# Pair sums of the third layer made by matmul with a 0/1 matrix, in groups of 8 heads by halves of the experts

### What is the reference?

```python
x = x + _L1_ffn_ref(_layernorm(x, axis=-1), ...)
# _L1_ffn_ref, NUM_KEYS = 45, K_PER_HEAD = 8, N_HEADS = 8
h = act(jnp.einsum('btd,cd->btc', hidden_states, W_up) + b_up)      # act is silu
h = jnp.einsum('btc,pc->btp', h, W_down) + b_down
q = jnp.einsum('btp,rp->btr', h, W_q)
q = q.reshape(b, t, 2, N_HEADS, D_RETR // 2).transpose(2, 0, 1, 3, 4)
sim = jnp.einsum('pbthn,hkpn->pbthk', q, keys)
scores, idx = lax.top_k(sim, K_PER_HEAD)
sx, sy = (scores[0], scores[1])
ix, iy = (idx[0], idx[1])
all_scores = (sx[..., :, None] + sy[..., None, :]).reshape(b, t, N_HEADS, K_PER_HEAD * K_PER_HEAD)
all_indices = (ix[..., :, None] * NUM_KEYS + iy[..., None, :]).reshape(...)
sc, pk = lax.top_k(all_scores, K_PER_HEAD)
indices = jnp.take_along_axis(all_indices, pk, axis=-1)
de = down_embed[indices]
ue = up_embed[indices]
z = jnp.einsum('btd,bthkd->bthk', h, de)
z = act(z * jax.nn.softmax(sc, axis=-1))
out = jnp.einsum('bthk,bthkd->btd', z, ue)
```

### What was edited?

TensorE turns the sims of a tile (8 transposes) and multiplies them by a 0/1 matrix that has a one for each of the two keys of a pair: the pair sums then stand in PSUM, in a ring of three slots of 1024 columns. ScalarE takes Exp from the ring; VectorE compares the same sums with the threshold and multiplies by z in one pass; GpSimd multiplies the two products. The 2025 experts go in two halves, of 1024 and 1001, so there are 16 groups of 8 heads and 128 units. The sims, their transposes, z and the output share the ring. VectorE now copies the sims, z and the accumulated sum out of PSUM. The threshold is lowered by a rounding margin.

```diff
-        k.bank = [ctx.enter_context(nc.psum_tensor(f"bank{i}", [P, 512], F32)) for i in range(8)]
+        k.psum = ctx.enter_context(nc.psum_tensor("psum", [P, 4096], F32))
+        k.bank = [k.psum[:, 512 * i:512 * (i + 1)] for i in range(8)]
...
+K_HALF = ((0, 1024), (1024, K_E - 1024))
+K_GROUPS = 2 * NT
+K_UNITS = K_GROUPS * K_NH
+K_EARLY = 3
+
+
+def ring_places():
+
+    at = {}
+
+    def take(*job):
+        at[job] = len(at)
+
+    take("sim", 0)
+    take("simT", 0)
+    take("z", 0, 0)
+    take("z", 0, 1)
+    for h in range(K_EARLY):
+        take("s", h)
+    for g in range(K_GROUPS):
+        t, half = divmod(g, 2)
+        for h in range(K_EARLY, K_NH):
+            take("s", K_NH * g + h)
+        if t + 1 < NT:
+            if half == 0:
+                take("sim", t + 1)
+            else:
+                take("simT", t + 1)
+                take("z", t + 1, 0)
+                take("z", t + 1, 1)
+        if half == 1 and t:
+            take("out", t - 1)
+        if g + 1 < K_GROUPS:
+            for h in range(K_EARLY):
+                take("s", K_NH * (g + 1) + h)
+    take("out", NT - 1)
+    return at
+
+
 def l3(k):
...
+    pick = area(flat(k.ctx), 0, K_E)
+    NE = 8
+    et = area(k.WA, 0, NE, 1024)
+    zt = [area(k.WA, 8192, K_E), area(k.WB, 11008, K_E)]
+    ut = ([area(k.WB, 11008 + K_E * i, K_E) for i in (1, 2)] + [area(k.SC, K_E * i, K_E) for i in range(4)]
+          + [area(k.WB, K_E * i, K_E) for i in range(2)])
+    simT = area(k.SC, 8100, 2, K_NH, P)
+    sim = area(k.SC, 10148, 2, K_NH, NK2)
...
+    place = ring_places()
+    ring = [k.psum[:, 1024 * i:1024 * (i + 1)] for i in range(3)]
+    accP = k.psum[:, 3072:4096]
+
+    def slot(*job):
+        return ring[place[job] % 3]
+
+    def unit(u):
+        g, h = divmod(u, K_NH)
+        t, half = divmod(g, 2)
+        c0, cn = K_HALF[half]
+        return t, h, c0, cn
...
+            def wait_ring(*job):
+
+                if place[job] >= 3:
+                    pe.wait_ge(ring_used, place[job] - 2)
+
+            def sims(t):
+                wait_ring("sim", t)
                 for half in range(2):
-                    last = nc.tensor.matmul(bank[4 + 2 * (t % 2) + half][:, 0:360], privT[:, t * P:(t + 1) * P],
+                    last = nc.tensor.matmul(slot("sim", t)[:, half * 512:half * 512 + 360], privT[:, t * P:(t + 1) * P],
                                             G[:, half * 360:(half + 1) * 360], start=True, stop=True)
-                last.then_inc(sim_full, 1)
-            pe.wait_ge(sim_used, NT)
-            wait_weights(pe, k, "l3_embeds")
-
-            def z_scores(t):
-                for j, (c0, cn) in enumerate(ZC):
-                    u = 4 * t + j
-                    wait_slot(pe, zused, u, 2)
-                    nc.tensor.matmul(bank[4 + u % 2][:, 0:cn], privT[:, t * P:(t + 1) * P], v["down_e"][:, c0:c0 + cn],
-                                     start=True, stop=True).then_inc(zfull, 1)
-
-            def accumulate(i):
-
-                t, h = divmod(i, K_NH)
-                if h == 0 and t:
-                    pe.wait_ge(accT_ready, 4 * t)
-                pe.wait_ge(silu_done, i + 1)
+                last.then_inc(ring_full, 1)
+
+            def turn_sims(t):
+                wait_ring("simT", t)
+                pe.wait_ge(ring_used, place["sim", t] + 1)
+                for h in range(K_NH):
+                    last = nc.tensor.transpose(slot("simT", t)[0:NK2, h * P:(h + 1) * P], sim[:, t % 2, h, :], k.ident[:])
+                last.then_inc(ring_full, 1)
+
+            def z_scores(t, half):
+                wait_ring("z", t, half)
+                c0, cn = K_HALF[half]
+                for j in range(0, cn, 512):
+                    m = min(512, cn - j)
+                    last = nc.tensor.matmul(slot("z", t, half)[:, j:j + m], privT[:, t * P:(t + 1) * P],
+                                            v["down_e"][:, c0 + j:c0 + j + m], start=True, stop=True)
+                last.then_inc(ring_full, 1)
+
+            def scores(u):
+                t, h, c0, cn = unit(u)
+                pe.wait_ge(ring_used, place["simT", t] + 1)
+                wait_ring("s", u)
+                for j in range(0, cn, 512):
+                    m = min(512, cn - j)
+                    last = nc.tensor.matmul(slot("s", u)[:, j:j + m], simT[0:NK2, t % 2, h, :],
+                                            pick[0:NK2, c0 + j:c0 + j + m], start=True, stop=True)
+                last.then_inc(ring_full, 1)
+
+            def accumulate(u):
+                t, h, c0, cn = unit(u)
+                if h == 0 and u:
+                    pe.wait_ge(accT_ready, 2 * (u // K_NH))
+                pe.wait_ge(silu_done, u + 1)
+                for j in range(0, cn, P):
+                    m = min(P, cn - j)
+                    last = nc.tensor.matmul(accP[0:m, j:j + P], ut[h][:, c0 + j:c0 + j + m], k.ident[:],
+                                            start=(h == 0 and j % 512 == 0), stop=(h == K_NH - 1), skip_group_check=True)
+                last.then_inc(acc_done, 1)
+
+            def output(t):
+                wait_ring("out", t)
+                pe.wait_ge(accT_ready, 4 * (t + 1))
                 for c in range(K_CH):
                     m = min(P, K_E - c * P)
-                    last = nc.tensor.matmul(bank[c // 4][0:m, (c % 4) * P:(c % 4 + 1) * P], ut[i % NS][:, c * P:c * P + m],
-                                            k.ident[:], start=(h == 0 and c % 4 == 0), stop=(h == K_NH - 1),
-                                            skip_group_check=True)
-                last.then_inc(acc_done, 1)
-
-            def output(t):
-                pe.wait_ge(accT_ready, 4 * (t + 1))
-                wait_slot(pe, o_used, t, 1)
-                for c in range(K_CH):
-                    m = min(P, K_E - c * P)
-                    last = nc.tensor.matmul(bank[6][:, 0:D], accT[0:m, c, :], v["up_e"][0:m, c, :],
+                    last = nc.tensor.matmul(slot("out", t)[:, 0:D], accT[0:m, c, :], v["up_e"][0:m, c, :],
                                             start=(c == 0), stop=(c == K_CH - 1))
-                last.then_inc(o_full, 1)
-
-            z_scores(0)
-            z_scores(1)
-            for t in range(NT):
-                for h in range(K_NH):
-                    accumulate(t * K_NH + h)
-                if t + 2 < NT:
-                    z_scores(t + 2)
-                output(t)
+                last.then_inc(ring_full, 1)
+
+            sims(0)
+            turn_sims(0)
+            wait_weights(pe, k, "l3_embeds")
+            z_scores(0, 0)
+            z_scores(0, 1)
+            pe.wait_ge(pick_ready, 1)
+            for h in range(K_EARLY):
+                scores(h)
+            for g in range(K_GROUPS):
+                t, half = divmod(g, 2)
+                u, done = K_NH * g, K_NH * (g - 1)
+                for h in range(K_EARLY, K_NH):
+                    scores(u + h)
+                if g:
+                    accumulate(done)
+                    accumulate(done + 1)
+                if t + 1 < NT:
+                    if half == 0:
+                        sims(t + 1)
+                    else:
+                        turn_sims(t + 1)
+                        z_scores(t + 1, 0)
+                        z_scores(t + 1, 1)
+                if g:
+                    accumulate(done + 2)
+                    accumulate(done + 3)
+                if half == 1 and t:
+                    output(t - 1)
+                if g:
+                    accumulate(done + 4)
+                if g + 1 < K_GROUPS:
+                    for h in range(K_EARLY):
+                        scores(u + K_NH + h)
+                if g:
+                    for h in range(5, K_NH):
+                        accumulate(done + h)
+            for h in range(K_NH):
+                accumulate(K_UNITS - K_NH + h)
+            output(NT - 1)
...
+            def keep_turned(t):
+                wait_full("simT", t)
+                nc.vector.tensor_copy(simT[0:NK2, t % 2, :, :].rearrange("p h n -> p (h n)"),
+                                      slot("simT", t)[0:NK2, :]).then_inc(ring_used, 1)
+
+            def keep_z(t, half):
+                wait_full("z", t, half)
+                c0, cn = K_HALF[half]
+                nc.vector.tensor_copy(zt[t % 2][:, c0:c0 + cn], slot("z", t, half)[:, 0:cn]).then_inc(ring_used, 1)
...
+            def masked(u):
+
+                t, h, c0, cn = unit(u)
+                wait_slot(dve, acc_done, u, 2 * K_NH)
+                if h == 0:
+                    dve.wait_ge(ring_used, place["z", t, 1] + 1)
+                dve.wait_ge(exp_done, u + 1)
+                nc.vector.scalar_tensor_tensor(ut[h][:, c0:c0 + cn], slot("s", u)[:, 0:cn], thr[:, t, h:h + 1],
+                                               zt[t % 2][:, c0:c0 + cn], ALU.is_ge, ALU.mult).then_inc(ring_used, 1)
+
+            def turned(g):
+                t, half = divmod(g, 2)
```

(197 more changed lines are left out.)

### Where does the old version spend its time?

One profiled execution on the slowest core, in us unless ns is written; L12 is line 12 of the kernel. 1 busy time (PEld: TensorE's weight loads), 2 busy tenths in 40 slices (PEclk: granted clock), 3 DMA queues, 4 the chain that ended last, 5 costly groups with the idle time before them and its releaser, 6 DMA issues. The chain is left out here.

```text
span 2140.9 us, 25113 instructions
## 1 busy us (share of the span) xinstructions
PE 1745.9 (82%) x9243; PEld 1348.5 (63%) x9243; DVE 1434.4 (67%) x2505; ACT 954.0 (45%) x1527; POOL 810.7 (38%) x473
## 2 busy tenths in 40 slices
PE   6996989999987456856477687984999669999998
PEld 3664646666643446755466635663888549999998
DVE  3555657767612999999999625567445586666666
ACT  2432145555435366565566412222221145666564
POOL 3710000000003758646676122101554127666765
PEclk8996999999989678878788888995999869999999
DMA  3003100000010000000000040000000201111000
GB/s 113 1 1 133 35 12 1 0 1 1 0 60 0 0 1 1 1 1 1 1 1 1 1 187 1 1 0 0 1 1 1 101 21 55 45 50 45 26 1 21
DMA packets 16186, 49.28 MB, mean 23 GB/s; under 512 B 3640, under 2 KB 4544, under 8 KB 14016
## 3 DMA queue, kind: packets, MB, share of 16 engines
q1 hardware_dynamic: 16064, 47.68, 6.3%
HBM read 46.62 MB, written 1.05 MB: 22 GB/s over the span
## 5 line engine op out<-in xcount | busy, mean ns | idle before, releaser
L1277 POOL TENSOR_TENSOR WB_sb<-SC_sb 128x2025 f32<-128x2025 f32 x36 | 191.9, 5359 | 611.4 <-ACT SC_sb L1298 560.8
L2083 DVE SCALAR_TENSOR_TENSOR x_sb<-bank,SC_late_sb,x_sb 128x256 f32<-128x256 f32 x512 | 206.3, 476 | 128.8 <-PE bank L2014 128.8
L2119 POOL TENSOR_TENSOR l_a_lo_sb<-SC_late_sb,l_a_hi_sb 128x512 fp32r<-128x512 f32 x136 | 177.3, 1306 | 64.1 <-ACT SC_late_sb L2104 64.1
L1192 PE MATMUL bank<-ident_sb,WB_sb 128*128 128x128 f32 (+1 forms) x1152 | 142.0, 288 | 38.3 <-ACT WB_sb L1325 38.3
L1192 PEld LDWEIGHTS bank<-ident_sb,WB_sb 128*128 128x128 f32 (+1 forms) x1152 | 140.2, 203 | 40.3 <-ACT WB_sb L1325 40.1
L2014 PE MATMUL bank<-l_w_hi_sb,l_a_hi_sb 128*128 128x256 f32 x544 | 153.7, 282 | 1.1 <-DVE x_sb L2078 1.1
L2014 PE MATMUL bank<-l_w_hi_sb,l_a_lo_sb 128*128 128x256 f32 x544 | 153.9, 283 | 0.0
L2014 PE MATMUL bank<-l_w_lo_sb,l_a_hi_sb 128*128 128x256 f32 x544 | 153.9, 283 | 0.0
L1277 POOL TENSOR_TENSOR SC_sb<-SC_sb 128x2025 f32<-128x2025 f32 x21 | 114.0, 5449 | 82.3 <-PE bank L1192 82.3
L2099 ACT ACTIVATE SC_late_sb<-bank 128x512 f32<-128x512 f32 x136 | 80.2, 590 | 143.1 <-PE bank L2000 143.1
L1261 DVE SCALAR_TENSOR_TENSOR WB_sb<-WB_sb,l_thr_sb,WA_sb 128x2025 f32<-128x2025 f32 x36 | 130.9, 3637 | 9.7 <-ACT WA_sb L1319 9.7
(11 more groups left out here) (387 smaller groups left out, 4547.7 us busy)
## 6 DMA issues: line engine op xcount, KB each, us to landing
WA_late_sb<-experts SPq DMA_DIRECT2D x68, 256.0 KB, 2.7
WB_sb<-l_gu SPq DMA_DIRECT2D x1, 5632.0 KB, 20.3
WB_sb<-l_dn SPq DMA_DIRECT2D x1, 3072.0 KB, 27.1
ctx_sb<-ctx SPq DMA_DIRECT2D x2, 1024.0 KB, 4.9
WB_sb<-l_w SPq DMA_DIRECT2D x2, 1024.0 KB
WA_sb<-l_wq SPq DMA_DIRECT2D x1, 2048.0 KB, 12.0
WA_sb<-l_wo SPq DMA_DIRECT2D x1, 2048.0 KB, 17.9
WB_sb<-l_up_e SPq DMA_DIRECT2D x1, 2048.0 KB, 9.8
```

The costliest lines, as they stand in the source:

```text
L1192: last = nc.tensor.matmul(bank[c // 4][0:m, (c % 4) * P:(c % 4 + 1) * P], ut[i % NS][:, c * P:c * P + m], k.ident[:], start=(h == 0 and c ...
L1277: nc.gpsimd.tensor_tensor(ut[i % NS].rearrange("p (a b) -> p a b", b=K_NK), sim[:, t, h, :].unsqueeze(2).to_broadcast([P, K_NK, K_NK]), si ...
L2083: last = nc.vector.scalar_tensor_tensor(k.x[:, t, :], src[:, m * D:(m + 1) * D], route[:, t, i - R_SHC:i - R_SHC + 1], k.x[:, t, :], ALU.m ...
L2119: nc.gpsimd.tensor_tensor(aT[1][:, i % R_AHEAD, ts], sq[:, g % 4, :], aT[0][:, i % R_AHEAD, ts].bitcast(F32), ALU.subtract).then_inc(a_lo_ ...
```

### How long did it take before?

| | |
|---|---|
| time, median of three runs | 2143.19 us (2141.21 to 2143.64) |
| span of the profiled execution | 2140.9 us |
| PE busy (TensorE matmul) | 1745.9 us (82%) |
| DVE busy (VectorE) | 1434.4 us (67%) |
| ACT busy (ScalarE) | 954.0 us (45%) |
| POOL busy (GpSimd) | 810.7 us (38%) |
| mean granted clock of TensorE | 0.889 of full |

### Did it help?

Change in run time: +3.7%.

The changed kernel takes 2222.82 us (median of four runs, 2221.68 to 2223.72) against 2142.57 us for the kernel before in the same runs: a ratio of 1.0374 (95% interval 1.0359 to 1.0389), 80 us slower. 2208 us had been forecast.

The account below looks back on a forecast made before the run. The prediction took TensorE's work to bound the changed loop: 576 us of work, 49 of Silu waits and 25 for start, tail and ring make 650 us against 584, 66 us slower: 2208 us, range 2160 to 2255.

Parts of the forecast that it names:

- TensorE became the bound: Token-tile loop: f32 pair sums give TensorE a third large job, 221 us for 64 heads; VectorE and GpSimd stay below it.
- 576 us of work: TensorE in the stage at full clock: sums 221, accumulation 232, outputs 71, z 28, sims 10, transposes 14 us.
- 49 us of waits for Silu: Each group's first accumulation waits for a Silu behind the last Exp: 3.3 us, 49 us over 15 groups.
- 25 us for start, tail and ring: Estimated extra for the loop's start (turning, choosing, first masks), its tail and ring waits: 25 us.
- already the length of the old stage: TensorE's predicted 576 us of work set against the old stage's 584 us, so TensorE becomes the bound.
- The output: TensorE's output matmuls in the stage, priced at 8.86 us x 8 = 71 us.
- The transposes: 64 new TensorE transposes of the sims, priced at an accumulation matmul's 0.226 us each, 14 us.
- The clock: A granted TensorE clock below full would add to the forecast; denser work makes that less likely; no size given.
- The strongest way to no loss: PSUM ring and early scores hide nearly every wait: 576 us plus 4, about 2139 us; chances 0.07 faster, 0.04 within 0.2%.

### Why was the prediction right, and where its sum was off?

**TensorE became the bound, as said.** The prediction held that the pair sums as f32 matmuls bring TensorE's work in the stage up to the length of the old stage, so that TensorE takes over from VectorE as the engine that bounds it. Before, VectorE was busy for 72.58 of 73 us of the loop and TensorE for 47.14; after, VectorE for 28.98 and TensorE for 69.15. With the sums alone made in bf16, and the wait for Silu as long as before, the kernel took 2096.99 us in a single run, in place of 2222.82. What VectorE and GpSimd were relieved of had no further worth once they were no longer the bound.

**The main cause of the 80 us is that on this new bound a wait was put, once in each group.** ScalarE takes all eight Exp of a group and only then a Silu, for which TensorE's next accumulation waits. That is 15 waits, 56.9 us. Behind each of them two accumulations take 5.21 to 6.77 us in place of 3.74, some 30 us more in all. With the first two Silu taken earlier, in ScalarE's idle time, and nothing else moved, the kernel took 2143.29 us, level with the kernel before (ratio 1.0007, 0.9989 to 1.0024; half of its runs lie near 2138 us and half near 2150). With the waits kept but filled with matmuls that are thrown away it took 2197.95 us: the 24.9 us less are the clock's part.

**Why even the kernel without these waits is not faster.** At full clock TensorE's work in the stage is 549 us by the rows after: sums 512 records x 0.43 = 220, accumulation 2048 x 0.1114 = 228, output 8 x 7.15 = 57, z 8 x 3.4 = 27, sims 8 x 1.2 = 10, transposes 8 x 0.9 = 7, each price read from rows at full clock, most of them from a row's start to the start of the next. The old stage took 584 us, so TensorE's work alone falls 35 us short of it. The kernel with two Silu taken early spends 588 us from its first sims matmul (668.0 us) to the end of its last output (1256.2 us) in the traced run. Of the 39 us above its work, some 22 are the start of the loop, in which TensorE ran at or near half clock, and 17 are small waits, 8.5 of them for the ring. What the kernel would take without these was not tried.

**The terms of the sum.** It said 576 us of work, 49 us of waits for Silu and 25 us for start, tail and ring: 650 us. The stage took 664 us (664.2 to 1328.6), and the parts measured, with the low clock as a term of its own, are 549 + 57 + 8 + 52 = 666.

- Work was put 27 us too high, and the statement that it is already the length of the old stage was wrong by 35 us: low clock and waits made up the length. The output was taken from a row of 8.86 us as if at full clock; the granted clock in that stretch was 0.81, and at full clock it takes 7.15 us, 14 us less over eight tiles. The transposes were priced like accumulations of two records each, but 64 of them left 64 records, 7 us in place of 14.
- The wait was put at 3.3 us and measured 3.80: an Exp of 1.11, a table load of 1.28, a Silu of 1.07 us, and the handovers.
- The clock was left out of the sum, with the argument that denser work would keep it high. It cost 52 us: 30 behind the 15 waits and 22 in the first two groups, where 28 records of the sums took 24.23 us and 20 took 16.85. This was the mis-sized term. That the work came out too high, and that start, ring and tail waits were 8 us and not 25, brought the total back to within 15 us; that the time came so close was luck, while the two causes, TensorE as the bound and the wait for Silu, were as said.

**The other side of the forecast.** The strongest way to no loss was named as a kernel in which nearly every wait is hidden, at about 2139 us. It was not this kernel's order of work, but the kernel with two Silu taken early, in which most of the waits are gone, came to 2143.29 us. That these lie so near is again in part luck: the forecast had 576 us of work and 4 of waits, that kernel 549 of work, 22 of low clock and 17 of waits.

**The clock, as rows show it.** The granted clock in the accumulation behind the wait (926.9 to 932.3 us) was 0.68, a mixture of its two levels, 1.2 and 2.4 GHz, after 1.00 in the 12 us before, at whose end TensorE had stood still for 3.8 us. Cut finer, it is 0.53, 0.50, 0.50 and 0.76 in the first four microseconds behind the wait and 1.00 after them. With the same wait filled by matmuls, the accumulation ran at 1.00. The Trainium skill says the same of a kernel whose loop waits for DMA ("TensorE: Matmul & The Clock Gate", section "HAM oscillation — how this bites in real kernels"): where each pass of a loop waits, the clock is throttled in the wait and each burst starts slow, so that the price is paid once per pass. This case's trace agrees that each burst starts slow, at 1.5 to 3.0 us in each of 15 passes, here behind a wait for ScalarE; over the wait itself (923.2 to 926.9 us) its rows still show 1.00.

**Grouping by table.** The Trainium skill ("ScalarE: Activation LUTs", section "Rules for kernel authors") advises to do all functions of one table before switching to the next. The changed kernel does that, with two loads in each group. Here it cost time: the kernel with four loads in each group, two Silu taken early, was 79.5 us faster, since ScalarE was not the bound and the grouping held up the engine that was.

### What carries over to other kernels?

When work is moved off the bounding engine, add up the full-clock work of the engine that receives it: if that comes near the length of the old stage, as 549 us of 584 did here, its waits and its stretches at low clock decide between gain and loss. Every wait of the new bound is paid in full, and more where its clock is low behind it: 3.8 us cost 5.3 to 6.8 here. Then let the idle engines serve the bound first: two results early in each group, at the price of two more table loads, were worth some 80 us here. And before a row is used as a price, look up the granted clock of its own stretch.

### What did the runs show of the hardware that was not expected?

- At the start of the loop the clock stayed low under dense work: from 671 to 699 us TensorE was busy for 26.08 of 28 us at a granted clock of 0.56, and from 674.8 us on at 0.50. The wait of 1.92 us stood at the beginning of this. The clock rose around 701 us, after four matmul records of the sims, and was low again (0.51) from 708.3 to 725 us, behind a wait of 1.67 us. Why it stayed low stays open.
- The ten runs with two Silu early fall into two bunches, five from 2137.72 to 2139.17 us at a mean granted clock of 0.940 to 0.941 and five from 2147.41 to 2150.76 us at 0.931 to 0.933. The trace is of one of the latter. With the waits filled by matmuls, too, one run of four lies 12 us below the others (2185.42 at 0.941, against 0.934 to 0.936). Whether the first bunch ran the start of the loop at full clock was not tried; the 24.23 us burst at half clock would be worth 12 us.
- VectorE's mask, which now reads one operand in PSUM, took 1.25 to 1.29 us for 1001 or 1024 columns in all 128 units, though GpSimd was busy for 278 of the stage's 664 us. Before, with both operands in SBUF, it took 2.31 to 5.71 us for 2025 columns. The Trainium skill ("GPSIMD Engine Reference", section "1. Specifications") says that GpSimd and VectorE share their way to SBUF and contend when VectorE reads two inputs there; the two spreads agree with that.
